# Head pairs outside and query tiles inside in a fused attention and mixture-of-experts layer on eight cores

## The diff under test

Attention has pairs of heads outside and the four query tiles inside, so a pair takes 128 ticks. The first stage keeps all normalised, transposed rows on chip in bf16 (XH, 64 KB per partition) and makes keys and queries of pair 0 and values of pairs 0 and 1 alone. The quanta behind the ticks of pair n are the projections of pair n+1 (queries 4 units of 8 matmuls, keys 8 units; values 8 units of 16 matmuls of 256 columns), and the sampled scores and maxima that bound the pair's exponent; VectorE takes all of them out of PSUM through the same two banks as before. Weights of projections come pair by pair. The last pair has the output projection of tile 0 behind it. The rest (output projection of tiles 1 to 3, norms, transposes, router, and the shared network for all 16 row blocks, with its weights loaded once and kept) runs behind attention, with Silu in place of Tanh. Queries don't go through DRAM any more. The experts' code is as before but for the places of its buffers and the start of its first loads.

```diff
--- before.py
+++ after.py
+FILL0, FILL1 = 8, 127
+def pair_units(p):
+    q = [("q", s, 8) for s in range(4)]
+    sg = [("s", i, 3 if p < 6 else 2) for i in range(8)] + [("g", 0, 3), ("g", 1, 3)]
+    if p < 6:
+        return q + [x for i in range(8) for x in (("k", i, 8), ("v", i, 8))] + sg
+    if p == 6:
+        return q + [("k", i, 8) for i in range(8)] + sg
+    return [("f", 0, 16), ("f", 1, 16), ("w", 0, 20)] + [("o", i, 9) for i in range(8)]
+UNITS = [pair_units(_p) for _p in range(8)]
+UNO = []
+UTOT = 0
+for _p in range(8):
+    UNO.append([])
+    for _kind, _i, _q in UNITS[_p]:
+        UNO[_p].append(UTOT)
+        UTOT += 2 if _kind == "s" else 0 if _kind == "w" else 1
+QEND = [[sum(_x[2] for _x in UNITS[_p][:_k + 1]) for _k in range(len(UNITS[_p]))]
+        for _p in range(8)]
+def quota(p, tick):
     if tick < FILL0:
         return 0
+    return min(QEND[p][-1], -(-(tick - FILL0 + 1) * QEND[p][-1] // (FILL1 - FILL0)))
+def done_tick(p, k):
     t = FILL0
+    while quota(p, t) < QEND[p][k]:
         t += 1
     return t
...
+    sb("XH", [128, 8, 4096], BF16, kf)
+    sb("WKQ", [128, 2, 2, 8, 128], BF16, kf + 65536)
+    sb("WVP", [128, 2, 8, 256], BF16, kf + 73728)
+    sb("VA0", [128, 32, 260], BF16, kf + 81920)
+    sb("KP0", [128, 4096], BF16, kf + 98560)
+    sb("XLNB", [128, 2, 1024], BF16, kf + 106752)
...
+    load_kq(GP, E, S, 0)
+    load_v(GP, E, S, 0)
+    load_kq(GP, E, S, 1)
+    load_v(GP, E, S, 1)
     for k in range(NCAST_S):
+        if k < 8:
+            GP.wait_ge(S["tp"], 3 * k + 8)
         cast_shared(GP, E, S, k)
     GP.wait_ge(S["castS"], 16 * NCAST_S)
     for k in range(NCAST_E):
+        n, i = divmod(k, 13)
+        if i == 0 and n + 2 < 8:
+            if n == 0:
+                GP.wait_ge(S["k0e"], 12)
+            else:
+                GP.wait_ge(S["free"], UNO[n][0])
+            load_kq(GP, E, S, n + 2)
+            if n == 1:
+                GP.wait_ge(S["v0e"], 16)
+                load_v(GP, E, S, 2)
+            if n == 3:
+                load_v(GP, E, S, 3)
         cast_expert(GP, E, S, k)
...
+def samples_pe(nc, E, n, i):
+    TE = nc.tensor
+    K = E[f"KP{n % 2}"]
+    TE.matmul(E["PS"][:, 6, :], K[0:64, 512 * i:512 * i + 128], E["QSAMP"][0:64, :],
+              start=True, stop=True, tile_position=(0, 0))
+    return TE.matmul(E["PS"][:, 7, :], K[64:128, 512 * i:512 * i + 128], E["QSAMP"][64:128, :],
+                     start=True, stop=True, tile_position=(64, 0))
...
+    for (kind, i, quanta), u in zip(UNITS[p], UNO[p]):
+        if kind in "qk":
+            if (kind, i) == ("q", 0):
+                TE.wait_ge(S["wkq"][n % 2], 32 * (n // 2 + 1))
+            claim(u, False)
             for dc in range(8):
+                mm = TE.matmul(unit_bank(E, u), E["WKQ"][:, n % 2, 1 if kind == "q" else 0, dc, :],
+                               E["XH"][:, dc, 512 * i:512 * i + 512], start=(dc == 0),
+                               stop=(dc == 7))
                 if dc == 7:
                     mm.then_inc(S["unit"], 1)
                 yield
+        elif kind == "v":
+            m = p // 2 + 1
+            if i == 0 and p % 2 == 0:
+                TE.wait_ge(S["wvp"][m % 2], 16 * (m // 2 + 1))
+            claim(u, False)
+            for e in range(2):
+                o = 128 * (16 * (p % 2) + 2 * i + e)
+                for dc in range(8):
+                    mm = TE.matmul(unit_bank(E, u)[:, 256 * e:256 * e + 256],
+                                   E["XH"][:, dc, o:o + 128], E["WVP"][:, m % 2, dc, :],
+                                   start=(dc == 0), stop=(dc == 7))
+                    if e == 1 and dc == 7:
+                        mm.then_inc(S["unit"], 1)
+                    if dc % 2 == 1:
+                        yield
+        elif kind == "s":
+            claim(u, True)
+            samples_pe(nc, E, n, i).then_inc(S["unit"], 2)
+            for _ in range(quanta):
+                yield
+        elif kind == "g":
+            claim(u, False)
+            TE.wait_ge(S["ng"], 3 * n + 1 + i)
+            guard_pe(nc, E, i, 6 + u % 2).then_inc(S["unit"], 1)
+            for _ in range(quanta):
+                yield
...
+        p, q = divmod(g, 128)
+        t, j = divmod(q, 32)
+        b = 2 * (g % 2)
+        K, Q = E[f"KP{p % 2}"], E[f"QP{p % 2}"]
+        if q == 0 and p >= 1:
+            TE.wait_ge(S["free"], UNO[p - 1][-1] + 1)
         if g >= 2:
             TE.wait_ge(S["exp"], g - 1)
...
+        for _ in range(quota(p, tick) - quota(p, tick - 1)):
+            next(units, None)
+        if tick == 127:
...
+    SY.wait_ge(S["free"], UNO[7][0])
+    for k in range(2):
+        SY.dma_start(out=E["SW"][:, k, :], in_=ws[k]).then_inc(S["swl"][k], 16)
+    SY.wait_ge(S["pv"], 768)
+    SY.wait_ge(S["qk"], 896)
+    SY.dma_start(out=E["BOR"][:], in_=E["d_bor"][:]).then_inc(S["bor"], 16)
+    for j in range(4):
+        SY.dma_start(out=E["XY"][:, j, :], in_=r3[j]).then_inc(S["xy"][j], 16)
+    for k in range(2, 10):
+        SY.dma_start(out=E["SW"][:, k, :], in_=ws[k]).then_inc(S["swl"][k], 16)
...
+    def evac(p, kind, i, u):
+        n = p + 1
+        if kind == "w":
+            fixed_parts()
+            return
+        VE.wait_ge(S["unit"], u + (2 if kind == "s" else 1))
+        ps = unit_bank(E, u)
+        if kind in "qk":
+            if n >= 2:
+                VE.wait_ge(S["qk"], 128 * (n - 1))
+            dst, b = (E[f"QP{n % 2}"], "bq") if kind == "q" else (E[f"KP{n % 2}"], "bk")
+            VE.tensor_scalar(dst[:, 512 * i:512 * i + 512], ps, E[b][:, n:n + 1], None,
+                             ALU.add).then_inc(S["free"], 1)
+            if kind == "q":
+                VE.drain()
+                sample_queries(nc, E, n, i)
+                VE.drain()
+        elif kind == "v":
+            m = p // 2 + 1
+            c = 16 * (p % 2) + 2 * i
+            if m >= 2:
+                VE.wait_ge(S["pv"], 256 * (m - 1))
+            VE.tensor_copy(E[f"VA{m % 2}"][:, c:c + 2, :].rearrange(
+                "p c (h e) -> p c h e", e=65)[:, :, :, 0:64],
+                ps.rearrange("p (c h e) -> p c h e", c=2, e=64)).then_inc(S["free"], 1)
+        elif kind == "s":
+            sample_max(nc, E, i).then_inc(S["free"], 2)
+            if i == 7:
+                guard_dve(nc, E, n, 0, None)
+                VE.drain().then_inc(S["ng"], 1)
+        elif kind == "g":
+            guard_dve(nc, E, n, 1 + i, 6 + u % 2).then_inc(S["free"], 1)
+            VE.drain().then_inc(S["ng"], 1)
...
+def post_pe(nc, E, S, spread):
+    TE = nc.tensor
+    PS = E["PS"]
+    SW = E["SW"]
+    def out_unit(t, j, h):
+        i = 8 * (t - 1) + 2 * j + h
+        if i == 16:
+            TE.wait_ge(S["hd"], 32)
+        if i >= 4:
+            TE.wait_ge(S["t2"], i - 3)
+        for _ in project(nc, E, PS[:, i % 4, :], t, j, h, S["to"]):
+            pass
+    def transposes(k):
+        b = 4 + 2 * (k % 2)
+        if k == 0:
+            TE.wait_ge(S["cp"], 64)
+        elif k == 1:
+            TE.wait_ge(S["rl"], 32)
+        else:
+            TE.wait_ge(S["tg"], k - 1)
+        TE.wait_ge(S["tn"], k + 1)
+        for h in range(2):
+            for c in range(4):
+                dc = 4 * h + c
+                mm = TE.transpose(PS[:, b + h, 128 * c:128 * c + 128],
+                                  E["XL"][:, k % 2, 128 * dc:128 * dc + 128], E["identf"][:])
+            mm.then_inc(S["tt"], 1)
+    def router(k):
+        TE.wait_ge(S["t3"], k + 1)
+        TE.wait_ge(S["th"], k + 1)
+        for dc in range(8):
+            mm = TE.matmul(PS[:, 4 + 2 * (k % 2), 0:8], E["X32T"][:, k % 2, dc, :],
+                           E["wr32"][:, dc, :], start=(dc == 0), stop=(dc == 7))
+        mm.then_inc(S["tr"], 1)
+    def first(i):
+        t, hc = FIRST[i // 16], i % 16
+        r = 2 + hc // 2
+        TE.wait_ge(S["swl"][r], 16)
+        W = SW[:, r, :].rearrange("p (c k h) -> p c k h", c=8, k=2)
+        o = 128 * (hc % 2)
+        if i < 2:
+            TE.wait_ge(S["t2"], 24)
+        else:
+            TE.wait_ge(S["hx"], i - 1)
+        for k in range(2):
+            for dc in range(8):
+                mm = TE.matmul(PS[:, (2 * i + k) % 4, :], W[:, dc, k, o:o + 128],
+                               E[f"XL2T{t}"][:, dc, :], start=(dc == 0), stop=(dc == 7))
+            mm.then_inc(S["hw"], 1)
+    for t in range(3):
+        for j in range(4):
+            k = 4 * t + j
+            out_unit(t + 1, j, 0)
+            out_unit(t + 1, j, 1)
+            if k == 1:
+                spread(31)
+            transposes(k)
+            if k >= 1:
+                router(k - 1)
+    for j in range(4):
+        first(j)
+        transposes(12 + j)
+        router(11 + j)
+    first(4)
+    router(15)
+    for i in range(5, 64):
+        first(i)
+        if i == 8:
+            route_pe(nc, E, S)
+        if i == 18:
+            TE.wait_ge(S["oh"], 1)
+            for a in range(32):
```

(314 more changed lines are left out.)

1118 lines of the change are left out of this document (246 added, 872 removed), and 10 rows, old and new, of the table at.

## What the kernel has to compute

```python
def _L0_attn_ref(x, w_qkv, b_qkv, w_o, b_o):
    ...
    qkv = jnp.einsum('bld,ed->ble', x, w_qkv) + b_qkv
    q, k, v = jnp.split(qkv, 3, axis=-1)
    ...
    attn = jax.nn.softmax(jnp.einsum('blhc,bmhc->bhlm', q, k) * SCALE, axis=-1)
    heads = jnp.einsum('bhlm,bmhc->blhc', attn, v).reshape(b, l, d)
    return jnp.einsum('bld,ed->ble', heads, w_o) + b_o + x

def _L0_ffn_ref(x, Wr, rb, W1, W2, W3, Ws1, Ws2, Ws3):
    ...
    logits = jnp.einsum('bsd,de->bse', x, Wr) * SCALE
    _, idx = jax.lax.top_k(logits + rb, K)
    ...
    h = jnp.einsum('bsd,edh->bseh', x, W1) * jax.nn.silu(jnp.einsum('bsd,edh->bseh', x, W3))
    expert_out = jnp.einsum('bseh,ehd->bsed', h, W2)
    out = jnp.einsum('bsed,bse->bsd', expert_out, w_full)
    hs = jnp.einsum('bsd,dh->bsh', x, Ws1) * jax.nn.silu(jnp.einsum('bsd,dh->bsh', x, Ws3))
    return out + jnp.einsum('bsh,hd->bsd', hs, Ws2)

x = x + _L0_attn_ref(_layernorm(x, axis=-1), ...)
x = x + _L0_ffn_ref(_layernorm(x, axis=-1), ...)
```

## Where the time went without the edit

| | before |
|---|---|
| time, median (lowest to highest), us | 2909.12 (2906.39 to 3119.49) |
| profiled execution: time, span of its slowest core, us | 2931.1, 2929.6 |
| TensorE matmuls busy | 2674.2 us (91%) |
| ScalarE busy | 1417.8 us (48%), of it 1113.0 in the 1024 exponentials |
| VectorE busy | 956.9 us (33%) |
| mean DMA rate, bytes moved | 133 GB/s, 390.96 MB |
| chain that ended last | PE 81%, DMA 8%, DVE 5% |

### Its profile

How to read it: one execution, slowest core, us unless ns; L and a number is a source line. 1 busy time by engine, 2 the same in 40 slices (tenths; PEclk the granted TensorE clock), 3 DMA queues, 4 the chain that set the end, 5 groups by cost and what they waited for, 6 DMA issues and landing times.

```text
span 2929.6 us, 39322 instructions; the slowest of 8 cores (2881.1 to 2929.6 us)
## 1 busy us (share of the span) xinstructions
PE 2674.2 (91%) x12828; PEld 1080.2 (37%) x12828; DVE 956.9 (33%) x1726; ACT 1417.8 (48%) x1503; POOL 392.3 (13%) x430
## 2 busy tenths in 40 slices
PE   5998879999999979999899998979969999999998
PEld 2443322222333323333233332434434444444443
DVE  4335642232533235433254332612212221122121
ACT  3232339899788767787777876201111111111111
POOL 0000000000000000000000000003323333333331
PEclk9889999999999989999999999889989999999999
DMA  9788767667878898873321112486492574735262
GB/s 196 140 147 149 125 122 124 117 105 121 174 133 147 150 166 162 158 141 85 108 81 42 61 67 88 167 282 177 84 314 38 132 217 102 205 77 165 33 205 33
DMA packets 92847, 390.96 MB, mean 133 GB/s; under 512 B 35296, under 2 KB 46080, under 8 KB 75040
## 3 DMA queue, kind: packets, MB, share of 16 engines
q0 software_dynamic: 54368, 265.67, 46.1%
q1 hardware_dynamic: 36464, 122.24, 13.9%
q10 hardware_dynamic: 1824, 0.53, 0.1%
HBM read 849.94 MB, written 163.58 MB: 346 GB/s over the span
## 4 chain that ended last, share of the span: by engine, by line
PE 81%; DMA 8%; DVE 5%; issue 2%; DVEq 2%; ACT 1%; POOL 0%; another core or an unknown queue 0%; ACTq 0%; SPq 0%; POOLq 0%
PE PS L772 19%; PE PS L758 11%; PE PS L1751 8%; PE PS L1771 8%; PE PS L1765 8%; DMA XBG<-x2s,TOKW 6%; PE PS L386 6%; PE PS L727 5%; PE PS L398 4%; PE PS L740 3%; PE PS L1294 2%; DMA RING<-wsb 2%; PE PS L672 1%; PE PS L1316 1%; DVEq L984 1%
## 5 line engine op out<-in xcount | busy, mean ns | idle before, releaser
L860 ACT ACTIVATE PT<-PS,NEGG 128x1024 bf16<-128x1024 f32 x1024 | 1113.0, 1127 | 265.4 <-PE PS L760 201.6
L772 PE MATMUL PS<-PT,VA 128*65 128x512 bf16 x2048 | 651.8, 401 | 29.5 <-DVE RL L978 28.7
L1817 ACT ACTIVATE SILH<-PS 128x512 bf16<-128x512 f32 x156 | 93.1, 597 | 818.7 <-PE PS L1765 818.7
L758 PE MATMUL PS<-QF,KF 64*128 64x512 bf16 x1024 | 400.5, 391 | 21.2 <-ACT PT L860 7.8
L760 PE MATMUL PS<-QF,KF 64*128 64x512 bf16 x1024 | 403.5, 394 | 0.0
L1751 PE MATMUL PS<-W2S,HTB 128*128 128x512 bf16 x1248 | 286.3, 383 | 27.1 <-DVE HTB L1833 26.7
L1841 DVE TENSOR_TENSOR SILH<-PS,SILH 128x512 bf16<-128x512 f32 x156 | 107.9, 692 | 594.8 <-PE PS L1771 581.6
L1765 PE MATMUL PS<-W13S,XBT 128*128 128x512 bf16 x1248 | 294.8, 379 | 0.0
L1771 PE MATMUL PS<-W13S,XBT 128*128 128x512 bf16 x1248 | 294.8, 379 | 0.0
L1643 POOL DMA_INDIRECT W13S<-w13b,IDX x156 | 156.5, 1003 | 785.8 <-DVEq L1537 568.3
L772 PEld LDWEIGHTS PS<-PT,VA 128*65 128x65 bf16 x2048 | 150.9, 111 | 276.4 <-issue 275.3
(11 more groups left out here) (192 smaller groups left out, 2308.1 us busy)
## 6 DMA issues: line engine op xcount, KB each, us to landing
w13b<-w13f POOLq DMA_DIRECT2D x64, 1024.0 KB, 9.8
RING<-wsb SPq DMA_DIRECT2D x56, 1024.0 KB, 8.5
w2b<-w2f POOLq DMA_DIRECT2D x32, 1024.0 KB, 11.5
XT<-x_kv SPq DMA_DIRECT2D x32, 512.0 KB, 9.2
wsb<-wsf POOLq DMA_DIRECT2D x14, 1024.0 KB, 11.8
XY<-x_kv SPq DMA_DIRECT2D x12, 512.0 KB, 10.4
yscr<-XY SPq DMA_DIRECT2D x12, 512.0 KB, 7.0
x2s<-XL SPq DMA_DIRECT2D x12, 512.0 KB, 6.2
```

The source lines that it names most:

```text
L758: TE.matmul(PS[:, b, :], E["KF"][0:64, p, 128 * j:128 * j + 128], E["QF"][0:64, P % 2, :], start=True, stop=True, tile_position=(0, 0))
L772: mm = TE.matmul(PS[0:65, 4 + a, :], E["VA"][:, j, o:o + 65], E["PT"][:, g % 3, 512 * a:512 * a + 512], start=(j == 0), stop=(j == 31))
L860: AC.activation(E["PT"][:, g % 3, :], PS[:, 2 * (g % 2):2 * (g % 2) + 2, :].rearrange("p a q -> p (a q)"), AF.Exp, bias=E["NEGG"][:, P:P + ...
```

## Expected

The prediction took TensorE to set the pace nearly everywhere. It summed first stage 155, attention 1240, behind attention 470 and experts 944 to 2809 us against 2930 profiled, about 2790 us timed, range 2705 to 2895.

## On the chip

The edit saved 0.85% of the run time.

| | before | after |
|---|---|---|
| time, median (lowest to highest), us | 2907.76 (2901.98 to 3119.49†) | 2881.73 (2877.97 to 2883.1) |
| ratio, 95% interval | | 0.9915 [0.9895, 0.9935] |
| profiled execution: time, span, us | 2931.1, 2929.6 | 2877.97, 2875.8 |

The account below looks back on a forecast made before the run.

Parts of the forecast that it names:

- 944 (experts): Last stage, the experts: 944 us, the same figure as in the profile before.
- Price of a tick: Attention: 0.86 us of TensorE plus 0.22 per filler, about 1.21 us with 1.6 quanta; sampling ticks 1.12 us.
- Attention, 1240 us: Attention: 158 us for each of six pairs, 146 for the last two, 1240 us in place of 1402.
- First stage, 155 us: First stage: 16.8 MB of rows, with weights and casts beside them, at 154 GB/s, about 155 us in place of 430.
- Behind attention, 470 us: Behind attention: shared network's units, then projection, transposes and router of twelve row blocks, about 470 us in place of 147.
- The second layer of the shared network: Behind attention: 32 units at 3.5 to 4 us each, part of the 470 us.
- The step from profile to time: Whole kernel: 2809 us against 2930 in the profile becomes about 2790 us timed.
- The rival that was named: Attention: VectorE delays filler banks, ticks 1.45 us, attention 1485, time about 3030; slower by over 2% had chance 0.10.

## Looking back

### Why the prediction was wrong: right direction, gain too large

The forecast was 2790 us, 119 less than before, with attention and the first stage much shorter and the stretch behind attention longer. The kernel took 2881.7, 25 less. That this lies inside the stated range (2705 to 2895) says little: the gain was forecast nearly five times too large.

**The main cause.** TensorE sets the pace in both kernels, and the change chiefly moves its matmuls from one place to another where they cost no less: with the values' projection behind attention computed twice, attention grew by 107 us for the work of 384 matmuls of 512 columns, 0.28 us each, and a further one in a tick (the work on one block of keys) costs 0.22. So on core 3 of both kernels the 237 us by which the first stage shrank (400 to 163) and the 123 of attention (1403 to 1280) came back as 340 behind attention (147 to 487). What remains is 25 us, there and in the medians, 2906.4 to 2881.7. TensorE's idle time hardly moved: 249.8 us before and 241.0 after on core 3, 235.2 and 236.6 on core 1, 239.9 and 245.2 on core 2. Attention lost 41 us of it on core 3, the first stage gained 8 and the stage behind attention 24. Of those 41 only up to 28 can come from the query tile that had few matmuls behind its ticks, for it showed no more idle time than that.

The busy time fell by 16, 33 and 28 us on these three cores. Why is not shown. Their granted clock rose a little over the whole span, from 0.967 or 0.968 to 0.970, 0.976 and 0.972, and no run varies it. The fall of 58 us between the profiled cores is no measure of the change: on core 5 of before 64 matmuls of the first stage took 16.80 us at a clock of 0.82, on core 3 of the same execution 13.81 at 0.98. The Trainium skill (Perfetto Trace Analysis, Identifying the Most-Contended Engine) warns that the busy share of matmuls is no good measure of the distance to the roofline because they are pipelined, and names the share of peak FLOPs and the weight loads' share in its place. Matmuls and weight loads agree here that TensorE is no freer: matmuls 91% before and after, weight loads 37% and 39%.

**The steps that failed: terms of the sum.** The prediction put the stages at 155 (first) + 1240 (attention) + 470 (behind it) + 944 (experts) = 2809 us; on the slowest core they were 171 + 1274 + 489 + 942 = 2876.

- *Price of a tick*: right. It was put at 0.86 us and 0.22 for each matmul behind it (a filler); ticks with one took 1.08 us and with two 1.31, and four narrow matmuls (256 columns) cost no more than two wide. Ticks without real fillers, which only sample scores, were put at 1.12 us and took 1.0.
- *Attention, 1240 us*: mis-sized, 1274. A pair of heads took 160.5 us in place of 158, and 154 in place of 146 for the last two. The estimate allowed for a short wait where one pair follows another, but the wait comes at each of the 32 changes of query tile: TensorE waited 42.5 us in all for VectorE to copy the sums and weighted values out of PSUM. The page of the kernel before showed this wait with 28.7 us, and the price of a tick left it out. With half of these copies given to ScalarE this wait was gone, but TensorE waited some 54 us for exponentials instead, and the time stayed at 2880.3; what would shorten the borders stays open.
- *First stage, 155 us*: mis-sized, 171. The casts of the shared weights compete with the rows: with the casts held back the median landing of a row block fell from 14.4 to 6.9 us, attention began at 155.2 us, the forecast's figure, in place of 171.1, and the ratio to before went from 0.9915 to 0.988, about 10 us.
- *Behind attention, 470 us*: 489. The items named for it (64 units of 3.5 us, 32 of 3.5 to 4, twelve blocks of about 8) add up to 432 to 448 and not to 470; the 22 to 38 us more had no stated reason, and by luck they hid part of the largest miss of a single item. The second layer of the shared network was priced by its matmuls, 32 units at 3.5 to 4 us, 112 to 128 us; it took 160. Its rows y come back from DRAM through four small buffers, while 25 MB of the experts' first weights are loaded (41.24 MB at 251 GB/s from 1770 to 1934 us). With the reload left out the second layer took 114 us and the kernel 2835, 47 us less. With the experts' loads held back it took 111 us, but the experts then waited for their weights, at 327 GB/s, and the kernel stayed at 2882. So the two sets of transfers together hold this stretch. That its bytes alone do is not shown: at 327 GB/s the 41.24 MB would take 126 us (an estimate from these two rows), and with the loads held back the DMA engines were busy only 0.49 of the 111 us. An order between the two that were run is the rival left untested. The prediction priced only matmuls there and never asked what the buffers that come free would set in motion. The Trainium skill (DMA: Bandwidth & Descriptors, Issuing engines are not separate DMA queues) says that transfers interleave on the same 16 engines whoever issues them. The traces agree: the reload is issued by SyncE and the experts' loads by GpSimd, and the reload's median landing was 5.0 us beside those loads and 3.3 with them held back.
- *The step from profile to time*: 2809 us was set against a profiled execution of 2930 us and 19 us were taken off for the timed runs. But that execution lay above the others because its cores 4 to 7 had the low clock of 0.82 in the first stage and began attention 28 us late; the kernel after had no such loss to take off, and its profiled execution (2876) lay 6 below its median.

So of the 92 us between forecast and time (2790, 2882) 16 come from the first stage, 34 from attention, 19 from the stage behind it, -2 from the experts and 25 from the step from profile to time.

**The rival that was named** (VectorE holds up the two filler banks, ticks stay at 1.45 us) did not come: VectorE is busy 64 of 160 us in a pair, and TensorE's waits on filler banks are a few us in all.

That moved work keeps its price explains why hundreds of microseconds taken out of two stages left tens. New waits for DMA took some 57 us more, 47 for the reload and 10 for the casts, each measured alone. With both taken out the profiled execution took 2833.5 us: the gains added up on cores 0 to 3 (2813.7) and not on the slowest core.

### What to carry to other kernels

When one engine is busy nine tenths of the time, add up its idle time stage by stage before and after: moving its work gains little beyond the idle time that gets filled, less what opens elsewhere, here 41 us and 33, whatever the stages themselves shrink by. Price a stage that is moved into the open by its DMA traffic as well, with all loads that the buffers which come free will start, and look at whether a reordering shortens the transfers or only moves the wait. Look at the clock of all cores before a profile serves as the base of a forecast; here the slowest core of before owed 28 us to the clock of one execution.

### What the runs showed of the hardware

Copying one row of 512 out of PSUM took VectorE 0.69 us and ScalarE 0.59, and 64 rows of 512 took VectorE as long as one (0.68). Exponentials follow each other a tenth faster than one lasts: among sampling ticks 15 of them took 15.37 us, 1.02 us from one to the next, while an exponential of 128x1024 is shown with 1.11 us. The granted clock could differ by die within one execution: 0.82 on cores 4 to 7 and 0.97 to 0.98 on cores 0 to 3 in the first stage of before. In the 59 us behind the second layer, with the experts' loads held back, TensorE mostly waited for DMA and its mean granted clock was 0.70, against 1.00 in the 111 us of dense matmuls ahead of them.
